# Three-row bf16 biases, a 13-step FFN period and side pieces placed by a table of free steps

### Which function is being tuned?

```python
xn = layernorm(x)                                  # x: (4, 8192, 1024)
Bx = einsum('bld,ed->ble', xn, W_B) + b_B
h_t = tanh(A * h_(t-1) + Bx_t)                     # 8192 steps in sequence
s = einsum('lbd,ed->lbe', hs, W_C) + b_C
z = gelu(xn @ (alpha1 * sign(w1)).T + b1)          # 4096 FFN units, alpha: mean |w| of a row
g = silu(z @ (alpha2 * sign(w2)).T + b2)
out = x + s * g
```

### What was edited?

- The biases b_B and b_C are loaded into three partitions; two instructions of VectorE subtract the upper 16 bits, so that each row's upper half, read as bf16, is one of three parts of the bias. The bias matmuls have three rows in bf16 in the place of one in fp32.
- The preparation takes 30 steps per weight chunk (16 signs spread over them), the FFN 13 steps per chunk, and the second product's period is 208 steps. The FFN's first step FS follows from the tables. The first product is issued 16 steps ahead of its multiply (12 before).
- A table marks for each step whether VectorE and ScalarE have a side piece already; pieces go to the next free step. Waits and issues of DMAs and of the output product are tied to these steps.

```diff
+G = 13
+PS = 24
+CP = 30
+DVE_FREE = [True] * T
+ACT_FREE = [True] * T
+
+
+def place(free, start, n, every=1):
+
+    out = []
+    t = start
+    while len(out) < n:
+        if free[t]:
+            free[t] = False
+            out.append(t)
+            t += every
+        else:
+            t += 1
+    return out
...
+BXE_STEP = {}
+for _j, _t in enumerate(place(ACT_FREE, 6, 8, 5)):
+    BXE_STEP[0, _j] = _t
+for _b in range(1, 5):
+    for _v in range(4):
+        for _p, _t in enumerate(place(ACT_FREE, bx_step(_b, _v) + 16, 4)):
+            BXE_STEP[_b, 4 * _v + _p] = _t
+SIGN_STEP = {}
+for _n in range(16 * HC):
+    SIGN_STEP[_n] = place(ACT_FREE, PS + CP * (_n // 16) + CP * (_n % 16) // 16, 1)[0]
...
+def place_ln(n):
+    st = place(DVE_FREE, LN_BASE[n], 9)
+    nm = place(DVE_FREE, st[8] + 5, 8)
+    ev = place(DVE_FREE, nm[7] + 12, 4)
+    for i, t in list(enumerate(st)) + list(enumerate(nm, 11)) + list(enumerate(ev, 23)):
+        LN_AT[t] = (n, i)
+        LN_STEP[n, i] = t
+
+
+NPREP = 17
+for _n in range(2, NPREP):
+    place_ln(_n)
...
+ABS_STEP = {}
+for _c in range(HC):
+    _s = max(SIGN_STEP[16 * _c + 15] + 2, ABS_STEP[8 * _c - 1] + 1 if _c else 0)
+    for _p, _t in enumerate(place(DVE_FREE, _s, 8, 2)):
+        ABS_STEP[8 * _c + _p] = _t
+AL_STEP = {_c: ABS_STEP[8 * _c + 7] + 2 for _c in range(HC)}
+
+ALV_STEPS = place(DVE_FREE, AL_STEP[HC - 1] + 24, 5)
+FS = ALV_STEPS[4] + 19
+FS += -FS % G
...
+def f1_step(g):
+    return FS + G * g - 16
+
+
+def p_base(h):
+    return FS + 24 * G + 16 * G * h
+
+
+def f2_step(n):
+    h, k = divmod(n, HC)
+    return p_base(h) + 4 * k
...
+ZM_AT, ZA_AT, GL_AT = {}, {}, {}
+for _g in range(NI * HC):
+    for _f in range(2):
+        ZM_AT[FS + G * _g + 6 * _f] = (_g, _f)
+        ZA_AT[FS + G * _g + 6 * _f + 1] = (_g, _f)
+        GL_AT[FS + G * _g + 6 * _f + 3] = (_g, _f)
...
+EV = (("z1", 0), ("z2", 0), ("z1", 1), ("z2", 1), ("q", 0), ("q", 1))
+EV_STEP = {}
+TH_STEP = {}
+for _h in range(NPS):
+    _s = p_base(_h) + 131
+    for _n in range(16):
+        EV_STEP[_h, _n] = _s = place(DVE_FREE, _s, 1)[0]
+    for _b in range(2):
+        _s = max(EV_STEP[_h, 8 * _b + 7] + 1, TH_STEP[_h, 0, 3] + 1 if _b else 0)
+        for _p, _t in enumerate(place(ACT_FREE, _s, 4)):
+            TH_STEP[_h, _b, _p] = _t
+    for _b in range(2):
+        _s = max(EV_STEP[_h, 15 + 4 * _b], TH_STEP[_h, _b, 3] + 2)
+        for _p, _t in enumerate(place(DVE_FREE, _s, 4)):
+            EV_STEP[_h, 16 + 4 * _b + _p] = _t
...
+for _n in range(NPREP, NLN):
+    place_ln(_n)
...
+    _s = HALF + 128 * (_j + 1) + 1
+    for _n in (list(range(9)) + list(range(12, 20)) + list(range(25, 33))):
+        if _n in (12, 25):
+            _s += 13
+        _s = place(DVE_FREE, _s, 1)[0]
+        OUT_AT[_s] = (_j, _n)
+        OUT_STEP[_j, _n] = _s
...
+LN_LD = {LN_STEP[_n, 18] + 1: _n + 2 for _n in range(2, NLN - 2)}
+XM_ST = {LN_STEP[_n, 26] + 1: _n for _n in range(2, NLN) if LN_TILES[_n][0] == "m" and LN_TILES[_n][1] % 2 == 1}
+WCM_AT = {OUT_STEP[_j, 19 if _f else 8] + 1: (_j, _f) for _j in range(NJ - 1) for _f in range(2)}
+Y_AT = {OUT_STEP[_j, 32] + 1: _j for _j in range(NJ - 1)}
...
+WC_AT = {1200 + 64 * dc: dc for dc in range(DC)}
...
-        ones = sb("ones", 256)
+        ones = sb("ones", 256, BF16)
+
         zero = sb("zero", 512, BF16)
-        bB_sb = sb("bB_sb", D)
-        bC_sb = sb("bC_sb", D)
+        bB_h = E(nc.sbuf_tensor("bB_sb", [128, D], F32))
+        bC_h = E(nc.sbuf_tensor("bC_sb", [128, D], F32))
+        bB_sb, bC_sb = bB_h.ap(), bC_h.ap()
+        bB_hi = bB_h.bitcast(BF16).ap().rearrange("p (n k) -> p n k", k=2)[:, :, 1]
+        bC_hi = bC_h.bitcast(BF16).ap().rearrange("p (n k) -> p n k", k=2)[:, :, 1]
+        mrow = [sb(f"mrow{r}", 1) for r in range(2)]
...
+            for r in range(3):
+                sync.dma_start(out=bB_sb[r:r + 1, :], in_=bB_d).then_inc(s_c[2 + r], 16)
...
+            for r in range(2):
+                vector.tensor_scalar(out=mrow[r], in0=io_c[:, 0:1], scalar1=r + 1, scalar2=-1.0,
+                                     op0=ALU.is_ge, op1=ALU.mult).then_inc(s_mr, 1)
+            vector.wait_ge(s_mr, 2)
+            for r in range(3):
+                vector.wait_ge(s_c[2 + r], 16)
+            for r in range(2):
+                if r == 1:
+                    vector.wait_ge(s_bB, 1)
+                vector.scalar_tensor_tensor(out=bB_sb[0:3, :], in0=bB_hi[0:3, :], scalar=mrow[r][0:3, :],
+                                            in1=bB_sb[0:3, :], op0=ALU.mult, op1=ALU.add).then_inc(s_bB, 1)
...
-            tensor.wait_ge(s_c[2], 16)
+            tensor.wait_ge(s_bB, 2)
             for ec in range(DC):
-                i = tensor.matmul(out=bx0_ps[ec], lhsT=bB_sb[0:1, 128 * ec:128 * (ec + 1)], rhs=ones[0:1, :],
+                i = tensor.matmul(out=bx0_ps[ec], lhsT=bB_hi[0:3, 128 * ec:128 * (ec + 1)], rhs=ones[0:3, :],
...
-                        tensor.matmul(out=bx_ps[ec % 2], lhsT=bB_sb[0:1, 128 * ec:128 * (ec + 1)], rhs=ones[0:1, :],
+                        tensor.matmul(out=bx_ps[ec % 2], lhsT=bB_hi[0:3, 128 * ec:128 * (ec + 1)], rhs=ones[0:3, :],
...
-                tensor.matmul(out=wc_ps, lhsT=ones[0:1, 0:128], rhs=bC_sb[0:1, 512 * f:512 * (f + 1)],
+                tensor.matmul(out=wc_ps, lhsT=ones[0:3, 0:128], rhs=bC_hi[0:3, 512 * f:512 * (f + 1)],
...
-                if t in OUT_AT:
-                    j, n = OUT_AT[t]
-                    if n == 10:
-                        wc_mm(j, 0)
-                    elif n == 20:
-                        wc_mm(j, 1)
+                if t in WCM_AT:
+                    wc_mm(*WCM_AT[t])
```

More of the change, by code:

```diff
@@ L24 @@
 EPS = 1e-5
-FS = 672
-PS = 28
 NPS = 2 * NI
[L32 to L63, removed]
+G = 13
[14 more added lines that the diff above has]
+    return out
 def bx_step(b, v):
     return (90 if b == 1 else 256 * (b - 1) + 52) + 42 * v
[L70 to L80, removed]
+BXE_STEP = {}
[8 more added lines that the diff above has]
+    SIGN_STEP[_n] = place(ACT_FREE, PS + CP * (_n // 16) + CP * (_n % 16) // 16, 1)[0]
 LN_TILES = [("s", _k) for _k in range(4)]
@@ new lines @@
+NPREP = 17
[10 more added lines that the diff above has]
+FS += -FS % G
+assert LN_STEP[NPREP - 1, 26] < FS
+def f1_step(g):
+    return FS + G * g - 16
@@ new lines, in p_base @@
+def p_base(h):
[9 more added lines that the diff above has]
+        GL_AT[FS + G * _g + 6 * _f + 3] = (_g, _f)
+for _t in list(ZM_AT) + list(ZA_AT):
+    assert DVE_FREE[_t]
+    DVE_FREE[_t] = False
+for _t in GL_AT:
+    assert ACT_FREE[_t]
+    ACT_FREE[_t] = False
@@ new lines @@
+for _b in range(5, NB):
+    for _v in range(4):
+        for _p, _t in enumerate(place(ACT_FREE, bx_step(_b, _v) + 16, 4)):
+            BXE_STEP[_b, 4 * _v + _p] = _t
+for _t in range(T - 12, T - 4):
+    DVE_FREE[_t] = False
+EV = (("z1", 0), ("z2", 0), ("z1", 1), ("z2", 1), ("q", 0), ("q", 1))
[13 more added lines that the diff above has]
+            EV_STEP[_h, 16 + 4 * _b + _p] = _t
+    assert EV_STEP[_h, 23] < p_base(_h) + 16 * G - 4
@@ L108 @@
+for _n in range(NPREP, NLN):
+    place_ln(_n)
+for _n in range(2, NLN - 1):
+    assert LN_STEP[_n, 26] < LN_STEP[_n + 1, 18] and LN_STEP[_n, 18] < LN_STEP[_n + 1, 8]
+for _b in range(1, NB // 2):
+    assert LN_STEP[LN_OF["s", 2 * _b + 1], 26] < bx_step(_b, 0) + 1
 OUT_AT = {}
@@ L110 @@
 for _j in range(NJ - 1):
[L111 to L133, removed]
+    _s = HALF + 128 * (_j + 1) + 1
[5 more added lines that the diff above has]
+        OUT_STEP[_j, _n] = _s
+    assert _s < HALF + 128 * (_j + 2)
+LN_TR = {LN_STEP[_n, 18] + 1: _n for _n in range(2, NLN)}
+LN_LD = {LN_STEP[_n, 18] + 1: _n + 2 for _n in range(2, NLN - 2)}
+XM_ST = {LN_STEP[_n, 26] + 1: _n for _n in range(2, NLN) if LN_TILES[_n][0] == "m" and LN_TILES[_n][1] % 2 == 1}
+WCM_AT = {OUT_STEP[_j, 19 if _f else 8] + 1: (_j, _f) for _j in range(NJ - 1) for _f in range(2)}
+Y_AT = {OUT_STEP[_j, 32] + 1: _j for _j in range(NJ - 1)}
+SIGN_AT = {t: n for n, t in SIGN_STEP.items()}
+ABS_AT = {t: n for n, t in ABS_STEP.items()}
+AL_AT = {t: c for c, t in AL_STEP.items()}
 ST_AT = {SIGN_STEP[16 * c + 8 * f + 7] + 1: (c, f) for c in range(HC) for f in range(2)}
-ALV_STEPS = [t for t in range(AL_STEP[HC - 1] + 13, FS) if t % 7 in (0, 1, 3, 5)][:5]
-assert ALV_STEPS[4] < FS - 10, (ALV_STEPS, FS)
-WC_AT = {1000 + 64 * dc: dc for dc in range(DC)}
+WC_AT = {1200 + 64 * dc: dc for dc in range(DC)}
 F1_AT = {f1_step(g): g for g in range(NI * HC)}
 F2_AT = {f2_step(n): n for n in range(NPS * HC)}
-XF_AT = {i: FS + 448 * (i - 1) + 8 for i in range(2, NI)}
+XF_AT = {(FS + 32 * G * (i - 1) + 2 if i >= 2 else 480 + 180 * i): i for i in range(NI)}
 W1_AT = {f1_step(g - 3) + 8: g for g in range(3, NI * HC)}
@@ L145 @@
 BX_AT = {bx_step(b, v): (b, v) for b in range(1, NB) for v in range(4)}
[L146 to L153, removed]
+BXE_AT = {t: x for x, t in BXE_STEP.items()}
+EV_AT = {t: x for x, t in EV_STEP.items()}
+TH_AT = {t: x for x, t in TH_STEP.items()}
```

(72 more changed lines are left out.)

### What did one profiled run look like?

One profiled execution on the slowest core, in us unless ns is written; L12 is line 12 of the kernel. 1 busy time (PEld: TensorE's weight loads), 2 busy tenths in 40 slices (PEclk: granted clock), 3 DMA queues, 4 the chain that ended last, 5 costly groups with the idle time before them and its releaser, 6 DMA issues.

```text
span 3553.8 us, 68504 instructions; the slowest of 8 cores (3523.6 to 3553.8 us)
## 1 busy us (share of the span) xinstructions
PE 2368.9 (67%) x10500; PEld 1275.6 (36%) x10500; DVE 2960.6 (83%) x21589; ACT 2415.8 (68%) x18697; POOL 54.5 (2%) x147
## 2 busy tenths in 40 slices
PE   5898566666656676665666766666667666676644
PEld 3565333333333333333333333333333333333311
DVE  6677888888888988888888887888888888888877
ACT  6788666666666666666666676777677666777665
POOL 0000000000000000000000000000000000000000
PEclk7656567776776777777777777877778787877765
DMA  5556234443434444444344443434443444434322
GB/s 169 187 182 194 83 103 135 122 132 122 128 115 137 126 123 123 131 122 131 113 128 131 121 140 117 129 123 132 128 145 116 140 129 136 131 117 129 122 74 66
DMA packets 282255, 455.95 MB, mean 128 GB/s; under 512 B 31698, under 2 KB 162770, under 8 KB 277716
## 3 DMA queue, kind: packets, MB, share of 16 engines
q1 hardware_dynamic: 280660, 449.47, 41.1%
q0 software_dynamic: 1152, 2.10, 0.4%
HBM read 394.82 MB, written 58.72 MB: 128 GB/s over the span
## 4 chain that ended last, share of the span: by engine, by line
DVE 65%; ACT 18%; PE 12%; issue 4%; DMA 1%; SPq 0%; POOL 0%; DVEq 0%; ACTq 0%
DVE pk L604 22%; DVE pk L599 19%; ACT d L733 10%; ACT pk L733 6%; DVE pk L621 5%; DVE pk L629 5%; DVE xnq L462 3%; PE pk L849 3%; DVE stq L450 2%; PE pk L864 2%; PE pk L861 2%; PE pk L846 2%; DVE pk L517 1%; DVE raw L524 1%; DVE pk L537 1%
## 5 line engine op out<-in xcount | busy, mean ns | idle before, releaser
L733 ACT ACTIVATE d<-pk 128x4 f32<-128x4 f32 x8194 | 1060.5, 174 | 548.7 <-DVE pk L604 543.7
L604 DVE TENSOR_TENSOR_SCAN pk<-atab,d 128x8 f32<-128x8 f32 x8190 | 1098.3, 180 | 282.9 <-ACT d L733 279.9
L733 ACT ACTIVATE pk<-pk 128x4 f32<-128x4 f32 x8190 | 944.5, 159 | 507.7 <-DVE pk L599 507.2
L599 DVE TENSOR_TENSOR_SCAN pk<-pk,d 128x8 f32<-128x8 f32 x8192 | 1041.3, 173 | 236.6 <-ACT pk L733 195.5
L878 PE MATMUL pk<-xfT,w1r 128*128 128x256 bf16 x4096 | 716.5, 335 | 774.0 <-ACT h_odd L770 400.5
L878 PEld LDWEIGHTS pk<-xfT,w1r 128*128 128x128 bf16 x4096 | 459.6, 117 | 1071.8 <-issue 942.3
L849 PE MATMUL pk<-xsT,wb_sb 128*128 128x256 bf16 x1984 | 375.6, 354 | 0.0
L896 PE MATMUL pk<-w2r,h_odd 128*128 128x512 bf16 x1024 | 313.3, 442 | 33.2 <-DVE qb L550 20.9
L846 PE MATMUL pk<-ones,bB_sb 1*128 1x256 f32 x496 | 236.8, 568 | 140.6 <-ACT d L753 140.3
L621 DVE TENSOR_TENSOR pk<-pk,al 128x128 f32<-128x128 f32 x1024 | 290.5, 284 | 23.9 <-PE pk L878 23.9
L629 DVE TENSOR_TENSOR pk<-pk,b_sb 128x128 f32<-128x128 f32 x1024 | 290.2, 283 | 0.0
(11 more groups left out here) (72 smaller groups left out, 1716.8 us busy)
## 6 DMA issues: line engine op xcount, KB each, us to landing
w1r<-s_d SPq DMA_DIRECT2D x512, 256.0 KB, 3.3
w2r<-s_d SPq DMA_DIRECT2D x1024, 128.0 KB, 3.1
raw<-w SPq DMA_DIRECT2D x32, 1024.0 KB, 6.4
xq<-xp SPq DMA_DIRECT2D x32, 512.0 KB, 4.3
s_d<-stage SPq DMA_DIRECT2D x64, 256.0 KB, 6.8
xq<-xm SPq DMA_DIRECT2D x32, 512.0 KB, 4.3
q_d<-qb SPq DMA_DIRECT2D x64, 256.0 KB, 2.2
raw<-xm SPq DMA_DIRECT2D x32, 512.0 KB, 4.6
```

The lines of the kernel that those rows point to most:

```text
L599: i = vector.tensor_tensor_scan(out=u_ps[w][t % 8], data0=h_ps[w][t % 8], data1=d1s, initial=0.0, op0=ALU.mult, op1=ALU.add)
L604: i = vector.tensor_tensor_scan(out=u_ps[w][t % 8], data0=(amtab if t == HALF else atab)[:, 8 * w:8 * w + 8], data1=d1s, initial=0.0, op0= ...
L733: i = scalar.activation(out=h_out, in_=u_rd[w][t % 8], func=AF.Tanh)
```

### What were the times without the change?

| | |
|---|---|
| time, median of 3 (lowest to highest) | 3556.91 us (3555.05 to 3558.37) |
| the profiled execution: time; span of its slowest core | 3555.41 us; 3553.8 us |
| busy share VectorE (DVE), ScalarE (ACT), TensorE (PE) | 83%, 68%, 67% |
| chain that ended last: DVE, ACT, PE, issue | 65%, 18%, 12%, 4% |
| bias matmuls of Bx (L846), 1x256 fp32 | 496 x 568 ns, 236.8 us busy |
| bias matmuls of the output (L803), 1x512 fp32 | 124 x 842 ns, 93.5 us busy |
| tanh (L733), scans (L599, L604) | about 8,190 of each, twice |

### Faster or slower?

New time over old: 0.9754, so faster.

The changed kernel took 3469.85 us (3468.62 to 3471.06) against 3557.64 us beside it: ratio 0.9754, interval 0.9737 to 0.9771, or 88 us less. The forecast was 55 us less, and the measured time lies 2 us under the range.

A forecast was written before the change was run, and what follows sets the result against it. The prediction took two interleaved loops, scan on VectorE and tanh on ScalarE and back, to pace the kernel. Its sum was 3,557 - 45 (preparation) - 10 (main stage), about 3,502 us, range 3,472 to 3,532.

The forecast's parts named there:

- the worth of the shorter bias: Bias matmuls on TensorE: three-row bf16 takes most of a bias matmul's 0.5 us away; helps VectorE's main-stage waits.
- Setup: Before step 0: gains the bias splitting and loses fp32 matmuls, counted as nothing.
- Main stage: After the preparation: shorter bias helps VectorE's waits of 23.9 and 7.7 us, shorter period hurts; 10 us of gain.
- Preparation: While weights are prepared: nearly all waits go, 0.086 us over some 600 steps, 52 us, of which 45 counted.
- The shorter period hurts.: Main stage FFN: gelu of chunk g-2 and the multiply of chunk g are 17 steps apart instead of 18.
- its strongest way to a slower kernel: FFN's first product late at each of 512 chunks, 0.2 us each, adds 100 us: 3,612 us; chance of slower 0.04.
- The later start of the FFN costs nothing.: FFN starts near step 1,060 instead of 672, at 13 steps a chunk still ends before the recurrence; no cost.

### Why was the prediction right in direction and wrong in size?

**The main cause.** The kernel became faster because TensorE's bias matmuls became short. The three-row bf16 biases alone, in the old kernel with every step where it was, took 3489.8 us: 70 of the 88 us. The new steps alone (30 steps per weight chunk, 13 per FFN chunk, the table of free steps), with fp32 biases, took 3544.6 us, 15 us less than before. Leaving the bias matmuls out altogether gave 3485.06 us, so it was these matmuls, and not the loads or the splitting that came with the edit. What they gave was more than their own time: in the first 672 steps, where the weights are prepared, the biases alone took 17.7 us off the bias matmuls (24.7 to 7.0) and 40 us off TensorE's other matmuls (248.7 to 208.8), which the edit left as they were, while the granted clock was 0.72 there instead of 0.58. How much of the gain is the clock's was not tried by itself.

**The step that failed: the worth of the shorter bias.** The prediction said that the bf16 bias "takes most of the 0.5 us of a bias matmul away", and counted 10 us for the main stage, the loss by the shorter FFN period taken off, and nothing for the setup. The bias edit alone gained 25.7 us in the main stage and 5.8 in the setup. The 0.5 us was the busy time by record, but each fp32 matmul stands as two records: 496 for 248 matmuls. One cost 236.8 / 248 = 0.955 us and now costs 0.325; an output bias went from 93.5 / 62 = 1.51 us to 0.48. Over the kernel that is 341 us of TensorE's time brought down to 114, or 227 of the 284 us that TensorE lost. The prediction worked no price into its 10 us, so how much of the miss comes from the halved price stays open. The Trainium skill, "FP8 and Floating Point Precision", section TensorE Precision Notes, says that a true fp32 matmul makes four passes through the array. The trace agrees in the setup, where eight of them took 7.2 us and eight bf16 ones 1.9 us, a ratio of 3.8; over the whole kernel the ratios were 2.9 (Bx) and 3.1 (output).

**Setup.** Forecast nothing, measured 4.0 us. The fp32 bias matmuls stood straight in the way of the first step; 7.2 us became 1.9. Not all of that was won: with the loads and the splitting of the bias ahead of them, the first bias matmul started at 21.7 us instead of 20.3.

**Main stage (steps 672 to 8191).** Forecast 10 us, measured 26.1 (13.9 and 12.2). The bias edit alone gained 25.7 there, so the term was sized at less than half. Before, VectorE waited 23.9 us for the FFN's first product and 7.7 us for the output product; after, 3.8 us for the output product and none for the first.

**Preparation (steps 0 to 672).** Forecast 45 us out of 52 that were waiting; measured 53.4 on the slowest core, all of it (0.409 us a step after), and 47 by the medians of the eight cores. That the excess was waiting and no work was right, and so was the slower pace of 30 steps per weight chunk as a cure: the new steps alone gained 48 us here. But the biases alone, at the old pace, gained 34; both relieve the same engine, so they don't add, and with short biases the pace is worth only 19 us here. TensorE had been busy 273.5 of 328 us. The wait for stage stores, which the prediction gave to transfers that had too little time, was mostly TensorE's too: the queue that issues transfers stood 200.8 us behind the column sums, with ready stores behind a raw load in it. With three quarters of the wide sums' columns left out, and every transfer kept, ScalarE's wait for stores fell from 21.9 to 3.1 us.

**"The shorter period hurts."** The prediction feared that 13 steps per FFN chunk make the FFN's first product late; its strongest way to a slower kernel was 0.2 us of this at each of 512 chunks. That did not come: with short biases VectorE no longer waited for it, and with the new steps and fp32 biases it waited 9.4 us instead of 23.9. What the new steps alone did was to make steps 4095 to 8191 46 us longer, with the output product late by 43.1 us in all; which of them did it was not tried. With bf16 biases nothing of that is left. With the pace put back to 19 steps (and the FFN's start with it), and the 13-step FFN and the table of free steps kept, the kernel took 3489.84 us, the same as with the biases alone. So of the new steps only the pace counts, some 20 us, and it is the short bias that lets the rest of them, which makes room for that pace, go without loss.

**The later start of the FFN costs nothing.** The times bear it out: steps 672 to 8191 took 26 us less than before although they hold more of the preparation.

**Why the range failed.** The terms were set below what the waits allowed: 45 of 52 us in the preparation, and 10 of the 32 us of waits for the two products in the main stage. With all 52 us of waits, and these 32 us gone, the sum would have been 3,557 - 52 - 32 = 3,473 us, and 3,469 with the setup's 4 us.

### What carries over to other kernels?

Price a matmul by the program's count, not by the trace's records: an fp32 one stood here as two, and a bias of three bf16 rows cost TensorE as much (325 ns) as a matmul of 128 rows and the same 256 columns (321 ns). Where a side engine is nearly full in one stage (here TensorE, 273.5 of 328 us), look first for the work on it that can be made cheaper, and only then spread the stage; the two reliefs overlap, and a tighter schedule may depend on the first. A wait for a transfer is to be followed to the queue that issued it: here the stores were ready and stood behind another engine's lateness.

### What was not expected of the hardware?

Cutting the wide column sums to a quarter of their columns, in the kernel before, lowered TensorE's granted clock: 0.51 over steps 0 to 672, which is nearly all at the lower of its two levels (1.2 of 2.4 GHz), against 0.58 with the full sums and 0.72 with the full sums and bf16 biases, though the busy times of the first and the last were alike (221.7 us of 297 and 215.8 us of 294). So the share of busy time alone did not give the clock, and the gain of the lighter sums came with slower matmuls (the narrow column sums, unchanged, took 344 ns in 60 to 300 us, where the kernel before has 324). With both edits the clock was 0.54 and the stage took 284.6 us.

The cores of one execution differed in it, too. In the kernel before, steps 0 to 672 ran at 0.58 on the slowest core and took 328 us; on core 2 they ran at 0.68 and took 306 us. Which of the two is the cause, the clock or the longer stage, no run shows.
